# Two layout changes of a recommendation tower: 32x32 block transposes on VectorE in place of a store to DRAM and a load

**Profiler page.** One profiled execution on the slowest core, in us unless ns is written; L12 is line 12 of the kernel. 1 busy time (PEld: TensorE's weight loads), 2 busy tenths in 40 slices (PEclk: granted clock), 3 DMA queues, 4 the chain that ended last, 5 costly groups with the idle time before them and its releaser, 6 DMA issues.

```text
span 632.3 us, 17060 instructions
## 1 busy us (share of the span) xinstructions
PE 522.8 (83%) x6867; PEld 414.2 (66%) x6867; DVE 370.8 (59%) x845; ACT 283.9 (45%) x774; POOL 400.9 (63%) x425
## 2 busy tenths in 40 slices
PE   3767653849589989979899959997999699999877
PEld 3764542638377877767587738785778577867665
DVE  5533391745738676738486826684577647774510
ACT  0511141434536555535466525554455446555422
POOL 6777777777777777777777777777777774000000
PEclk9857775878879999979899969998999899999999
DMA  6716173483756778666758673869386936463310
GB/s 187 224 27 133 28 145 33 91 141 44 160 59 134 106 133 110 140 79 132 102 114 119 137 97 46 181 82 160 45 174 63 186 46 145 58 155 61 41 35 2
DMA packets 146955, 65.66 MB, mean 104 GB/s; under 512 B 131309, under 2 KB 132333, under 8 KB 146877
## 3 DMA queue, kind: packets, MB, share of 16 engines
q1 hardware_dynamic: 133566, 50.92, 40.9%
q0 software_dynamic: 13312, 13.66, 16.6%
HBM read 41.99 MB, written 22.55 MB: 102 GB/s over the span
## 4 chain that ended last, share of the span: by engine, by line
POOL 59%; issue 20%; PE 11%; DMA 7%; ACT 2%; DVE 1%; SPq 0%; ACTq 0%; DVEq 0%
POOL e_sb L406 59%; PE pW L627 3%; DMA z_dram<-zs 3%; DMA zb<-z_dram 2%; DMA e_sb<-tbl,idx_all 1%; PE pY L581 1%; PE pM L562 1%; PE pA L664 1%; PE pZ L497 1%; PE pA L522 1%; PE pA L700 1%; DMA idx_all<-ids 1%; PE pA L535 1%; PE pA L601 0%; PE pY L575 0%
## 5 line engine op out<-in xcount | busy, mean ns | idle before, releaser
L406 POOL DMA_INDIRECT e_sb<-tbl,idx_all x416 | 399.9, 961 | 129.1 <-issue 126.4
L1229 DVE TENSOR_REDUCE ssq<-sq 128x16 f32<-128x512 f32 x128 | 81.9, 681 | 52.9 <-ACT sq L926 51.0
L926 ACT ACTIVATE sq<-pY 128x512 f32<-128x512 f32 x128 | 69.5, 595 | 53.0 <-PE pY L581 53.0
L1242 DVE TENSOR_TENSOR T<-pY,rstd 128x512 f32<-128x512 f32 x128 | 88.5, 692 | 4.4
L522 PE MATMUL pA<-ident,e_sb 128*128 128x128 f32 x208 | 38.4, 335 | 56.6 <-DMA e_sb<-tbl,idx_all 56.6
L562 PE MATMUL pM<-mixw,en_sb 104*128 104x128 f32 x512 | 75.0, 293 | 2.7 <-DMA en_sb<-e_dram 2.7
L562 PEld LDWEIGHTS pM<-mixw,en_sb 104*128 104x128 f32 x512 | 68.5, 204 | 12.4 <-issue 7.5
L522 PEld LDWEIGHTS pA<-ident,e_sb 128*128 128x128 f32 x208 | 30.7, 174 | 64.3 <-DMA e_sb<-tbl,idx_all 60.9
L497 PE MATMUL pZ<-T 128*32 128x34 f32 x4096 | 60.2, 201 | 14.2 <-DVE T L1242 14.0
L581 PE MATMUL pY<-m_sb,lhs 64*128 64x256 f32 x512 | 70.7, 391 | 0.0
L497 PEld LDWEIGHTS pZ<-T 128*32 128x32 f32 x4096 | 45.7, 112 | 37.6 <-DVE T L1242 20.3
(11 more groups left out here) (162 smaller groups left out, 673.4 us busy)
## 6 DMA issues: line engine op xcount, KB each, us to landing
e_dram<-es_sb SPq DMA_DIRECT2D x32, 416.0 KB
en_sb<-e_dram SPq DMA_DIRECT2D x32, 416.0 KB
z_dram<-zs SPq DMA_DIRECT2D x32, 272.0 KB
zb<-z_dram SPq DMA_DIRECT2D x16, 544.0 KB
e_sb<-tbl,idx_all POOLq DMA_INDIRECT x416, 2.5
dt_all<-dT SPq DMA_DIRECT2D x2, 1024.0 KB, 5.3
wl<-WlT SPq DMA_DIRECT2D x1, 1024.0 KB
w<-W SPq DMA_DIRECT2D x2, 512.0 KB
```

What stands on the lines that cost most here:

```text
L406: pool.indirect_dma_start(out=e_sb[v][:, n * D:(n + 1) * D], out_offset=None, in_=tables[n], in_offset=bass.IndirectOffsetOnAxis(ap=idx_al ...
L926: nc.scalar.activation(sq[:, h, :], pY[:, h, :], ACT.Square).then_inc(sq_ready, 1)
L1229: V.tensor_reduce(ssq[:, h, :], sq[:, h, :].rearrange("e (b p) -> e b p", p=P), X, ALU.add)\
L1242: V.tensor_tensor(T[:, GC * c + h:GC * (c + 1):2, :, 0:P], pY[:, h, :].rearrange("e (k j p) -> e k j p", j=J, p=P), rstd2[:, h, :].rearran ...
```

**Old kernel.**

| | us |
|---|---|
| time before, median of 3 runs | 634.46 (629.04 to 634.97) |
| profiled execution, its own time | 633.99 |
| its span in the profile | 632.3 |
| busy in the span: TensorE | 522.8 (83%) |
| VectorE | 370.8 (59%) |
| ScalarE | 283.9 (45%) |
| GpSimd | 400.9 (63%) |
| mean granted TensorE clock | 0.908 |
| bytes moved | 65.66 MB, mean 104 GB/s |
| of the chain that ended last: GpSimd gathers | 59% |
| idle issue time | 20% |
| TensorE | 11% |
| DMA | 7% |

**Task.**

```python
e = stack([tbl_n[ids[:, n]] for n in range(26)], axis=1)      # 2048 x 26 x 64
x = layer_norm(dense_t @ Wd.T, gd, bd)                         # 2048 x 128
y = layer_norm(einsum('bnd,ed->bne', e, Ws), gs, bs)
y = layer_norm(einsum('bne,pn->bep', y, Wsi), gsi, bsi)        # 2048 x 128 x 32
T = concatenate([x[:, None, :], swapaxes(y, 1, 2)], axis=1)    # 2048 x 33 x 128
Z = einsum('bnd,bmd->bnm', T, T)
out = layer_norm(Z[:, TRIL_I, TRIL_J] @ Wl.T, gl, bl) * mask   # 384 of 512 in use
h = relu(concatenate([out, dense_t], axis=1) @ W_top1 + b_top1)
y = relu(h @ W_top2 + b_top2) @ W_top3
```

**Patch.** Both trips through DRAM go, with their semaphores and SyncE's whole loop. VectorE's transpose turns each 32x32 block (32 partitions by 32 elements) where it lies. For that the 26 fields are padded to 32 in es_sb and on the partitions of en_sb, so that the mixing product reads 128 partitions instead of 104, with zero weights on the padding. Partition block j of 32 now holds batch rows 32j to 32j+31, where before four neighbouring rows made a group; the x column is read in that order. e_turn turns es_sb (128 x 2048 elements) into en_sb in part c = 2, behind the second half of the scaling and ahead of the sums of squares. z_turn turns zs (128 x 1088) into zb in part c = 1 of the next tile. zb has one buffer instead of two, and lies with the features innermost, so the picking copies read other strides.

```diff
--- before.py
+++ after.py
@@ -35,7 +35,8 @@
 G = TB // J
 CH = 4
 GC = G // CH
-JN = J * NS
+NP = 32
+JN = J * NP
 JP = J * P
 W34 = P + 2
 ZW = 4 * W34
@@ -140,7 +141,7 @@
         var1 = sb("var1", [TB, NS])
         sd1 = sb("sd1", [TB, NS])
         rstd1 = sb("rstd1", [TB, NS])
-        es_sb = sb("es_sb", [TB, NS, D])
+        es_sb = sb("es_sb", [TB, NP, D])
         en_sb = [sb(f"en_sb{v}", [JN, G, D]) for v in range(2)]
         m_sb = sb("m_sb", [128, 2, 512])
@@ -150,7 +151,7 @@
         rstd2 = sb("rstd2", [E, 2, 16])
         T = sb("T", [E, G, J, W34])
         zs = [sb(f"zs{v}", [JP, G, W34]) for v in range(2)]
-        zb = [sb(f"zb{v}", [TB, P, W34]) for v in range(2)]
+        zb = sb("zb", [TB, W34, P])
         cz = sb("cz", [TB, 5 * 128])
         xt_hi = sb("xt_hi", [128, 5, TB], fp32r)
         xt_lo = sb("xt_lo", [128, 4, TB], fp32r)
@@ -269,18 +266,18 @@
                 tile(i, 1)
             tile(NT // 2 + 1, 0)
-        def rects(v, size):
-
-            base = zb[v][:, 0:1, 0:1]
-            free = [[2 * size * (W34 + 1), P // (2 * size)]] + ([[W34, size], [1, size]] if size > 1 else [])
-            return bass.AP(tensor=base.tensor, offset=base.offset + size * W34, ap=[base.ap[0]] + free)
+        def rects(size):
+
+            base = zb[:, 0:1, 0:1]
+            free = [[2 * size * (P + 1), P // (2 * size)]] + ([[P, size], [1, size]] if size > 1 else [])
+            return bass.AP(tensor=base.tensor, offset=base.offset + size * P, ap=[base.ap[0]] + free)
         early_dmas = [
             (ws[:, :], Ws), (vecs[:, 2:3], gs), (bs_rows[:, :], bs.broadcast_to((128, E))),
             (row_is[:, :], parts),
-            (wsi4[0:NS, :], WsiT), (wsi4[NS:2 * NS, :], WsiT), (wsi4[2 * NS:3 * NS, :], WsiT),
-            (wsi4[3 * NS:4 * NS, :], WsiT),
+            (wsi4[0:NS, :], WsiT), (wsi4[NP:NP + NS, :], WsiT), (wsi4[2 * NP:2 * NP + NS, :], WsiT),
+            (wsi4[3 * NP:3 * NP + NS, :], WsiT),
         ]
         dense_dmas = [(wd[:, :, :], WdT.rearrange("(k p) e -> p k e", p=128)), (vecs[:, 0:1], gd), (vecs[:, 1:2], bd)]
         pairs_dmas = [(gb[0:P, 0:1], gsi), (gb[0:P, 1:2], bsi), (gb[P:2 * P, 2:3], gsi), (gb[P:2 * P, 3:4], bsi),
@@ -331,54 +328,6 @@
             for dst, src in late_dmas:
                 sp.dma_start(dst, src).then_inc(w_late, 16)
-            def z_store(tz, w, h):
-
-
-                sp.wait_ge(zs_ready, 4 * (2 * tz + h + 1))
-                sp.sem_inc(sp_step, 1)
-                half = slice(G // 2 * h, G // 2 * (h + 1))
-                sp.dma_start(z_dram[bass.ds(tz, 1)].rearrange("o g j p q -> (o j p) g q")[:, half, :],
-                             zs[w][:, half, :]).then_inc(zs_stored[w], 16)
-
-            def tile(i, u):
-                t = 2 * i + u
-                v = 1 - u
-                if exists(t - 1):
-                    z_store(t - 1, v, 1)
-                    sp.wait_ge(zs_stored[v], 32 * (i + u))
-                    sp.sem_inc(sp_step, 1)
-
-                    if later(t - 2):
-                        sp.wait_ge(cz_dve, 7 * (t - 2))
-                        sp.sem_inc(sp_step, 1)
-                        sp.wait_ge(cz_act, 2 * (t - 2))
-                    sp.sem_inc(sp_step, 1)
-                    sp.dma_start(zb[v][:, :, :],
-                                 z_dram[bass.ds(t - 1, 1)].rearrange("o g j p q -> (o g j) p q"))\
-                      .then_inc(zb_loaded[v], 16)
-                if exists(t + 1):
-
-                    for h in range(2):
-                        half = slice(NS // 2 * h, NS // 2 * (h + 1))
-                        sp.wait_ge(scaled, 2 * (t + 1) + h + 1)
-                        sp.sem_inc(sp_step, 1)
-                        sp.dma_start(e_dram[bass.ds(t + 1, 1)].rearrange("o (b n) d -> (o b) n d", n=NS)[:, half, :],
-                                     es_sb[:, half, :]).then_inc(es_stored[v], 16)
-                    sp.wait_ge(es_stored[v], 32 * (i + u + 1))
-                    sp.sem_inc(sp_step, 1)
-
-                    if later(4 * t):
-                        sp.wait_ge(mix_full, 4 * t)
-                    sp.sem_inc(sp_step, 1)
-                    for h in range(2):
-                        half = slice(G // 2 * h, G // 2 * (h + 1))
-                        sp.dma_start(en_sb[v][:, half, :],
-                                     e_dram[bass.ds(t + 1, 1)].rearrange("o (g k) d -> (o k) g d", k=JN)[:, half, :])\
-                            .then_inc(en_loaded[v][h], 16)
-                if exists(t):
-                    z_store(t, u, 0)
-
-            tiles(sp, tile)
             sp.wait_ge(y_ready, NT // 2)
             sp.dma_start(y_out.rearrange("b o -> o b"), y_sb[:, :]).then_inc(y_stored, 16)
             sp.wait_ge(y_stored, 16)
@@ -392,10 +341,10 @@
                                     base=0, pattern=[[-1, 128]], channel_multiplier=1).then_inc(prep_pool, 1)
             nc.gpsimd.affine_select(out=blockmask[:, :], in_=blockmask[:, :], compare_op=ALU.is_ge, fill=0.0,
-                                    base=0, pattern=[[-NS, J]], channel_multiplier=1).then_inc(prep_pool, 1)
+                                    base=0, pattern=[[-NP, J]], channel_multiplier=1).then_inc(prep_pool, 1)
             pool.wait_ge(prep_pool, 4)
             nc.gpsimd.affine_select(out=blockmask[:, :], in_=blockmask[:, :], compare_op=ALU.is_ge, fill=0.0,
-                                    base=NS - 1, pattern=[[NS, J]], channel_multiplier=-1).then_inc(prep_pool, 1)
+                                    base=NP - 1, pattern=[[NP, J]], channel_multiplier=-1).then_inc(prep_pool, 1)
             pool.wait_ge(ids_in, 16)
             for t in range(NT):
@@ -549,8 +498,8 @@
                     if not exists(t):
                         return
-                    if c % 2 == 0:
-                        pe.wait_ge(en_loaded[w][c // 2], 16 * (ti + 1))
+                    if c == 0:
+                        pe.wait_ge(en_ready, t + 1)
                     if c == 0 and not later(t):
                         pe.wait_ge(late_dve, 3)
@@ -813,9 +762,9 @@
                     tz, c1, w = (t, c - 1, u) if c else (t - 1, CH - 1, v)
                     if not exists(tz):
                         return
-                    if c1 == 0 and f == 0 and later(32 * i):
-
-                        act.wait_ge(zs_stored[w], 32 * i)
+                    if c1 == 0 and f == 0 and later(tz - 1):
+
+                        act.wait_ge(zb_ready, tz - 1)
                     act.wait_ge(z_full, 8 * tz + 2 * c1 + f + 1)
                     groups = slice(GC * c1 + f, GC * (c1 + 1), 2)
                     copy(zs[w][:, groups, :], pZ[:, f, 0:ZW].rearrange("q (a w) -> q a w", w=W34))\
@@ -855,7 +804,7 @@
                     if later(8 * t + 2 * c - 6):
                         act.wait_ge(z_full, 8 * t + 2 * c - 6)
                     copy(T[:, GC * c:GC * (c + 1), :, P],
-                         x_all[:, bass.ds(TB * t + 32 * c, 32)].rearrange("e (g j) -> e g j", j=J))\
+                         x_all[:, TB * t:TB * (t + 1)].rearrange("e (j g) -> e g j", j=J)[:, GC * c:GC * (c + 1), :])\
                         .then_inc(xcol_ready, 1)
                 def z_features():
@@ -931,12 +880,12 @@
                         z_copy(c, 0)
                     if c == 2 and exists(t - 1):
-                        act.wait_ge(zb_loaded[v], 16 * (i + u))
+                        act.wait_ge(zb_ready, t)
                         if later(t - 1):
                             act.wait_ge(pair_full, t - 1)
-                        copy(cz[:, 0:256].rearrange("b (r c) -> b r c", c=16), zb[v][:, 16:32, 0:16])\
+                        copy(cz[:, 0:256].rearrange("b (r c) -> b r c", c=16), zb[:, 16:32, 0:16])\
                             .then_inc(cz_act, 1)
-                        copy(cz[:, 256:384].rearrange("b (s r c) -> b s r c", r=8, c=8), rects(v, 8))\
+                        copy(cz[:, 256:384].rearrange("b (s r c) -> b s r c", r=8, c=8), rects(8))\
                             .then_inc(cz_act, 1)
                     if exists(t):
                         for h in range(2):
@@ -1011,6 +960,8 @@
             V.memset(gb[:, :], 0.0)
+            V.memset(wsi4[:, :], 0.0)
+            V.memset(es_sb[:, NS:NP, :], 0.0)
             link(V.memset(wl[0:64, 4, :], 0.0))
             V.memset(eps[:, 0:1], EPS).then_inc(consts_ready, 1)
             V.memset(ones[:, :], 1.0)
@@ -1149,14 +1100,21 @@
                         dve.wait_ge(sd1_ready, s + 1)
                         V.reciprocal(rstd1[:, :], sd1[:, :]).then_inc(var1_ready, 1)
                         dve.wait_ge(var1_ready, 4 * s + 4)
-
-                        if later(32 * (i + 1)):
-                            dve.wait_ge(es_stored[u], 32 * (i + 1))
                     half = slice(NS // 2 * h, NS // 2 * (h + 1))
                     V.tensor_tensor(es_sb[:, half, :],
                                     e_sb[v][:, :].rearrange("b (n d) -> b n d", d=D)[:, half, :],
```

(51 more changed lines are left out.)

**Forecast.** GpSimd's gather issue was taken to set the end over most of the span, so only the part behind the last gather could move: 634.5 - 9 (DRAM trips) + 3.5 (turns) = 629 us, range 614 to 648.

**After the run.** New time over old: 1.056, so slower.

| | before | after |
|---|---|---|
| time, median (us) | 634.0 (629.04 to 634.97) | 668.4 (666.6 to 671.5) |
| ratio | | 1.056, 95% interval 1.050 to 1.062 |
| span of the profiled execution (us) | 632.3 | 669.7 |
| busy: TensorE / VectorE (us) | 522.8 / 370.8 | 535.5 / 469.8 |
| mean granted TensorE clock | 0.908 | 0.89 |

The account below looks back on a forecast made before the run.

Parts of the forecast that it names:

- What the removal of the DRAM trips brings: Behind the last gather, from 497.1 us on: faster landing and shorter waits for pair products, together about -9 us.
- One half of it, 4.5 us: Last gather of the tile before last: landing 7.07 us against median 2.5, beside DMA traffic that goes, about -4.5 us.
- waits for the pair products: Last tiles: 0.82 us for one tile, 1.20 in the tile before; in the final one transposes some 2.3 us earlier.
- The price of a turn: On VectorE, two turns per tile at about 1.18 ns an element: 2.4 and 1.3 us, 3.7 us a tile.
- the term that the forecast had for the turns: In the last tiles, 3 to 4 us of the turns' time on the path; 3.5 us in the sum.
- The spare time of a tile: TensorE waited 56.6 us in 10 stretches, so other engines have some 5.7 us to spare in about 33 us.
- The prediction's milder case: Turns at twice the price, 7.4 us a tile, eat the spare time: about 645 us; slower by over 1%: 0.22.
- The strongest rival: Every turn holds GpSimd from issuing for its length: 59 us more, about 685 us; slower by over 1%: 0.22.
- the issues of up to 1.77 us: GpSimd's gather issues of up to 1.77 us against 0.94: a sign that something stretches them already.
- The place: In the steady part, the turns' 3.7 us a tile fits the spare 5.7 us on VectorE.

**Why the prediction was wrong.**

The main cause of the 5.6%: the two turns on VectorE take 6.4 us a tile where some 3.5 us are spare, and they stand ahead of work that TensorE needs, so TensorE stands 4.0 to 4.7 us in a tile and then runs 3.4 or 6.8 us at 1.2 instead of 2.4 GHz. With the turns left out altogether the kernel took 624.1 us instead of 668.4. With turns that read and write without strides, 3.6 us a tile, it took 631.2. With the full turns, and TensorE's wait filled with useless products of 4.2 us that held the clock up, it took 645.2. So of the 44 us that the turns cost, 23 go when the clock is held up and 21 stay.

- **What the removal of the DRAM trips brings** was put at 9 us, from the end of the kernel. It holds, in size and place: with the turns left out the kernel was 8.0 us faster than before (624.1 against 632.1), and the part behind the issue of the last gather took 94.3 us instead of 102.3. One half of it, 4.5 us, was to come from the last gather of the tile before last, whose rows TensorE got 7.07 us after the issue. Without turns the same step of the chain reads:

```profile
495.24 2.42 DMA e_sb<-tbl,idx_all
```

That is 4.65 us less. The rest of the chain, from TensorE's first use of these rows to the end, took 125.0 us instead of 128.1, 3.1 us less where waits for the pair products were put at 4.5.

- **The price of a turn** was the first step that failed. It was taken from the scaling of the rows, 1.96 us for 2 x 832 elements, as 1.18 ns an element, so 3.7 us a tile. It measured 2.04 ns and 6.4 us. The scaling reads its elements one beside the other; the turns read theirs 64 and 34 elements apart. Without strides the same turns took 2.31 and 1.30 us, 3.6 us a tile, and the kernel took 631.2 us, the time of before and 2 us from the forecast of 629. Behind the last gather that kernel took 97.8 us, 3.5 more than without turns, which is the term that the forecast had for the turns. So at its own price the forecast comes out, and this step let the error in. The figure was right for another access pattern. The Trainium skill, page "SBUF — State Buffer", section "Door 1: The DMA port swizzle", says that accesses which cross to a new line of 16 bytes pay a penalty, so that fp32 is free only up to a stride of 4 elements. The two strides of 34 and 64 elements are beyond that, and the measured 2.04 against 1.13 ns agrees with its direction; the page gives no factor.

- **The spare time of a tile** was the second. It was read as 56.6 us in 10 waits, 5.7 us each, and used as if each tile had one. There are 16 tiles: 56.6 / 16 = 3.5 us. The third layer norm, which comes once a tile, gives the same: 29.0 us from one to the next where no gather is waited for, against a mean of 32.5. Not all of this is waiting: 30.1 of the 56.6 us lie in four waits up to 143 us, and the 13 tiles behind them waited 26.5 us, 2.0 a tile. The rest of the 3.5 us is, as an estimate, the slow clock behind these waits (37.5 of the 350 us from 150 to 500 us). The true turns of 6.4 us pass either figure, but with 3.5 us they pass it by 2.9 us in each tile. The kernels with one turn show the edge: no turn 624.1 us, that of 2.22 us alone 630.3, that of 4.18 us alone 636.6, both 668.4.

- **TensorE's clock** had no term at all, and it was worth 23 us. The prediction's milder case, a turn at twice the price (7.4 us a tile), was put at 645 us; the turns measured 6.4 us, less than that, and the kernel took 668.4. That it took 645.2 us with the clock held up is chance, since the case reckoned with 5.7 us to spare. What it left out is that a wait of TensorE in each tile lowers the clock behind it, worth 2.0 us a tile (35.8 against 33.8). The rows to see this were in the trace of before, where the clock fell to 0.50 behind the waits for gathers, but I read those waits only as spare time. Behind the wait that ended at 504.20 us, for instance (window, busy time of PE, PEld, DVE, ACT and POOL, then the granted clock, DMA share, GB/s):

```profile
502.00:504.00 2.00, 0.00 (x0) 0.00 (x0) 0.07 (x1) 0.00 (x0) 1.62 (x2) 0.52 1.26 160
504.00:506.00 2.00, 1.80 (x9) 1.80 (x10) 0.00 (x0) 0.60 (x1) 1.39 (x3) 0.50 1.20 123
506.00:508.00 2.00, 2.00 (x6) 1.61 (x6) 0.00 (x0) 0.60 (x1) 1.70 (x2) 0.50 0.46 35
```

The Trainium skill, page "TensorE: Matmul & The Clock Gate", section "HAM oscillation — how this bites in real kernels", warns of this, that idle gaps between groups of matmuls bring the slow clock back in the middle of a kernel; the trace agrees, with 54.6 of 350 us at half clock.

- **The strongest rival**, that a turn keeps GpSimd from issuing (about 685 us), did not happen. The median issue took 947 ns against 944, and in the changed kernel the 53 issues that ran beside a turn and not beside the scaling took 957 ns at most. The prediction took the issues of up to 1.77 us as a sign for the rival; from 150 us on they are those that ran into VectorE's scaling of the rows, seven before and nine after. GpSimd's new 20.0 us of waiting are for a buffer that the slower pipeline frees later. With TensorE's wait filled by 4.2 us of useless products it waited for no buffer, while the turns were as long as ever.

- **The place** was taken as neutral in the steady part. The same turns in pieces, with the second half of the scaling moved earlier, took 646.3 us, 22 us less, so half of the 44 us hangs on where the work stands and in what pieces, not on how much it is. Pieces in the same stretch of the tile did not keep TensorE from waiting 2 us, nor the clock from falling; neither the whole of a turn in another stretch nor pieces and filling products together were tried.

The forecast direction was wrong because the price was put too low and the spare time too high, so that the turns seemed to fit, and because the item that about doubles the loss once they don't fit, the slow clock, was missing.

**What to carry to other kernels.**

Price an operation from a row with the same access pattern, not only the same element count: here the same transpose cost 1.13 ns an element without strides and 2.04 ns with a strided read. Spare time is the idle sum divided by all tiles, not by the number of waits, and work put on a helper engine is nearly free only up to that. When it passes it and TensorE starts to wait once in a tile, add what the slow clock costs behind the wait, here 23 us beside the 21 us of the work itself.

**What the runs showed of the hardware.**

- Filling TensorE's wait with products that nobody reads made the kernel 23 us faster: 4.2 us of useless work in each of 13 tiles, granted clock 1.00 instead of 0.50 behind it. With 6.9 us of it, past the end of the wait, nearly all of the gain was gone (663.9 us).
- With the turn of the scaled rows alone, TensorE's waits for T, the normalized input of the pair products, were 2.8 us at the longest between 200 and 500 us, and the clock still fell behind them in most tiles. With the turns in pieces waits of about 2 us were enough, and with turns without strides waits of 1.3 to 1.9 us.
- The transpose of fp32 in 32x32 blocks did not slow GpSimd's issue of indirect DMAs (957 ns at most beside a turn alone, median 947 against 944), although one transpose lasts 4.2 us.
- VectorE's scaling of the rows, a product of two SBUF tiles, did slow it. In the nine kernels of this case 98 issues after 150 us took over 1.1 us; each of them had run into a scaling and ended 0.81 to 0.83 us after that scaling ended. How many of a kernel's issues meet a scaling depends on how the two fall together: three without turns and 15 with the turn of the pair products alone, where the last gather came 4.1 us later.
- Taking 45 of 66 MB of DMA traffic away sped up the gathers that run beside it. Before, TensorE got a tile's last rows 5.4 to 7.1 us after their gather was issued (the six tiles from 150 us on that waited for them); without trips through DRAM and without turns, 2.5 to 2.6 us (six tiles). The landing times of the gathers' line (median 2.5 us before and after) don't show this: the trace has them only for gathers of the first 70 us.
